# Routed experts in 39 blocks of 128 rows with double-buffered products, in place of 23 blocks of 256 rows

### Which function is being tuned?

```python
def _expert(x, w_up, w_down):                      # H = 256, F = 1024
    h = gelu(einsum('bsh,hf->bsf', x, w_up), approximate=False)
    return einsum('bsf,fh->bsh', h, w_down)
z = x                       # rows behind the two attentions, 2048 x 256
x = _layernorm(z)
shared_out = _expert(x, shared_up[0], shared_down[0])
probs = softmax(einsum('bsh,he->bse', x, router_w)) # 8 experts
top_k_prob, top_k_idx = top_k(probs, 2)
gates = einsum('bsk,bske->bse', top_k_prob, one_hot(top_k_idx, 8))
routed_out = sum(gates[..., e:e+1] * _expert(x, routed_up[e], routed_down[e]) for e in range(8))
return z + (shared_out + routed_out + x)
```

### What does the change do?

A block has 128 rows in place of 256, so there are 39 routed blocks in place of 23, and 6 shared blocks of 128 rows at the end in place of 3 of 256. An up product of a block has 48 matmuls as before, each over 128 columns in place of 256; a down product has 24 matmuls of 256 columns in place of 48. The buffers of the up products, of gelu's output and of the down products are doubled, and the waits are moved to match. In the tail two tiles are combined beside each of the later shared blocks. The core of the diff:

```diff
-RB = 2 * P
+RB = P
 ROUTED = (T * TOPK + E * (RB - 1)) // RB
-TAIL = 3
+TAIL = 6
 SHARED = NT - TAIL * RB // P
 SLOTS = (ROUTED + TAIL) * RB
...
-    A = RB // P
-    HALF = NF * RB // 2
+    NH = NF * RB
+    HALF = NH // 2
     NB = ROUTED + TAIL
     PAIRS = (ROUTED - 3) // 2
     REST = 2 + 2 * PAIRS
-    BESIDE = 4
-    assert ROUTED % 2 == 1 and TAIL >= 2
+    BESIDE = 2
+    assert ROUTED % 2 == 1 and NB % 2 == 1 and TAIL >= 4 and RB == P
     with ExitStack() as st:
         xb, s_xb = m.xb, m.s_xb
         xT = m.sb("xT", [P, 2, 2 * KC * RB], BF16, st)
-        h32 = m.sb("h32", [P, NF * RB], F32, st)
-
-        assert NT * 2 * D == 2 * 2 * NF * RB
-        hT = m.xhl[:].rearrange("p t r d -> p (t r d)").rearrange("p (b r n) -> p b r n", b=2, r=2)
-        ysb = m.sb("ysb", [P, 2, A, D], F32, st)
+        h32 = m.sb("h32", [P, 2, NH], F32, st)
+
+        assert NT * 2 * D >= 2 * 2 * NH
+        hT = m.xhl[:].rearrange("p t r d -> p (t r d)")[:, 0:4 * NH].rearrange("p (b r n) -> p b r n", b=2, r=2)
+        ysb = m.sb("ysb", [P, 2, D], F32, st)
 
         ya = (w_sb[:].rearrange("p e n -> p (e n)")[:, 0:2 * NT * TOPK * D].bitcast(F32)
               .rearrange("p (t k d) -> p t k d", k=TOPK, d=D))
-        p_x = m.pb("p_x", [P, 2, 2 * KC * RB], BF16, st)
-        p_h = m.pb("p_h", [P, NF * RB], F32, st)
-        p_y = m.pb("p_y7", [P, A, CH], F32, st)
+        p_x = m.pb("p_x", [P, 2, 4 * KC * RB], BF16, st)
+        p_h = m.pb("p_h", [P, 2, NH], F32, st)
+        p_y = m.pb("p_y7", [P, 2, CH], F32, st)
...
-                        for a in range(A):
-                            last = pe.transpose(p_x[:, r, n * RB + a * P:n * RB + (a + 1) * P],
-                                                xb[:, r, a, n * P:(n + 1) * P], m.identb[:])
+                        last = pe.transpose(p_x[:, r, n * P:(n + 1) * P], xb[:, r, 0, n * P:(n + 1) * P], m.identb[:])
                     last.then_inc(s_xt, 1)
 
...
                 def up(b, r, w0, first=False):
                     pe.wait_ge(s_xT, b + 1)
+                    if not first:
+                        pe.wait_ge(s_ge, 2 * b - 2)
                     for half in range(2):
-                        if not first:
-                            pe.wait_ge(s_ge, 2 * b + half - 1)
-                        up_products(pe, p_h, *source(w0), xT[:, r], half).then_inc(s_up, 1)
-
-                def down(b, r, w0, first=False):
-                    if not first:
-                        pe.wait_ge(s_ys, b)
+                        up_products(pe, p_h[:, r], *source(w0), xT[:, r], half).then_inc(s_up, 1)
+
+                def down(b, r, w0):
+                    pe.wait_ge(s_ys, b)
                     for half in range(2):
                         pe.wait_ge(s_hl, 2 * b + half + 1)
-                        last = down_products(pe, p_y, *source(w0), hT[:, r], half)
+                        last = down_products(pe, p_y[:, r:r + 1], *source(w0), hT[:, r], half)
                     last.then_inc(s_dn, 1)
 
...
-                def gelus(b, first=False):
+                def gelus(b, r, first=False):
                     for z in range(2):
                         half = slice(z * HALF, (z + 1) * HALF)
                         a.wait_ge(s_up, 2 * b + z + 1)
                         if not first:
-                            a.wait_ge(s_hl, 2 * b + z - 1)
-                        a.activation(h32[:, half], p_h[:, half], ACT.Gelu).then_inc(s_ge, 1)
-
-                gelus(0, first=True)
-                with a.Fori(0, NB - 1) as q:
-                    gelus(q + 1)
+                            a.wait_ge(s_hl, 2 * b + z - 3)
+                        a.activation(h32[:, r, half], p_h[:, r, half], ACT.Gelu).then_inc(s_ge, 1)
+
+                gelus(0, 0, first=True)
+                gelus(1, 1, first=True)
+                with a.Fori(0, (NB - 3) // 2) as q:
+                    for r in range(2):
+                        gelus(2 * q + 2 + r, r)
+                gelus(NB - 1, (NB - 1) % 2)
 
...
-                    v.tensor_copy(ysb[:, r], p_y[:, :, 0:D]).then_inc(s_ys, 1)
+                    v.tensor_copy(ysb[:, r], p_y[:, r, 0:D]).then_inc(s_ys, 1)
...
-                        for tiles in range(tiles, tiles + BESIDE):
-                            combine(tiles)
-                        tiles += 1
+                    if b >= ROUTED + 2:
+                        for t in range(tiles, tiles + BESIDE):
+                            combine(t)
+                        tiles += BESIDE
```

More of the change, by code:

```diff
@@ L1335, in store @@
                 def store(b, r):
-                    sp.wait_ge(s_ys, b + 1)
-                    sp.dma_start(m.y_slots[ds(b * RB, RB), :].rearrange("(a p) n -> p a n", p=P), ysb[:, r]
-                                 ).then_inc(s_yo[r], 16)
+                    sp.wait_ge(s_ys, b + 2)
+                    sp.dma_start(m.y_slots[ds(b * RB, RB), :], ysb[:, r]).then_inc(s_yo[r], 16)
                 for b in range(3):
@@ L1342, in _ @@
                     load(b + 2, b % 2)
-                with sp.Fori(0, (ROUTED - 3) // 2) as q:
+                with sp.Fori(0, PAIRS) as q:
                     for r in range(2):
@@ L1348, in _ @@
                         store(b - 1, r)
-                for b in range(ROUTED - 2, ROUTED + 1):
+                for b in range(ROUTED - 2, NB):
                     if b + 4 < NB:
@@ L1352, in _ @@
                         load(b + 4, b % 2)
-                    store(b - 1, (b - 1) % 2)
+                    if b <= ROUTED:
+                        store(b - 1, (b - 1) % 2)
                 for t in range(NT):
@@ L1407, in _ @@
                 transposes(1, 1, 0, first=True)
-                up(0, 0, weights_of(0), first=True)
+                before = weights_of(0)
+                up(0, 0, before, first=True)
                 transposes(2, 0, 1)
-                up(1, 1, weights_of(1))
+                w0 = weights_of(1)
+                up(1, 1, w0, first=True)
                 transposes(3, 1, 1)
-                down(0, 0, weights_of(0), first=True)
+                for half in range(2):
+                    pe.wait_ge(s_hl, half + 1)
+                    last = down_products(pe, p_y[:, 0:1], w, before, hT[:, 0], half)
+                last.then_inc(s_dn, 1)
                 with pe.Fori(0, PAIRS) as q:
@@ L1451, in copy_xT @@
                         v.wait_ge(s_up, 2 * b - 2)
-                    v.tensor_copy(xT[:, r, :], p_x[:, r, :]).then_inc(s_xT, 1)
+                    v.tensor_copy(xT[:, r, :], p_x[:, r, 0:2 * KC * RB]).then_inc(s_xT, 1)
                 def split(b, r, first=False):
@@ L1459, in split @@
                             v.wait_ge(s_dn, b - 1)
-                        v.tensor_copy(hT[:, r, 0, half], h32[:, half]).then_inc(s_hh, 1)
+                        v.tensor_copy(hT[:, r, 0, half], h32[:, r, half]).then_inc(s_hh, 1)
                         v.wait_ge(s_hh, 2 * b + z + 1)
-                        v.tensor_tensor(hT[:, r, 1, half], h32[:, half], hT[:, r, 0, half],
+                        v.tensor_tensor(hT[:, r, 1, half], h32[:, r, half], hT[:, r, 0, half],
                                         ALU.subtract).then_inc(s_hl, 1)
@@ L1469, in copy_y @@
                         v.wait_ge(s_yo[r], 16 * nth)
-                    v.tensor_copy(ysb[:, r], p_y[:, :, 0:D]).then_inc(s_ys, 1)
+                    v.tensor_copy(ysb[:, r], p_y[:, r, 0:D]).then_inc(s_ys, 1)
                 def add_y(b):
-                    first = SHARED + (b - ROUTED) * A
-                    xs = m.x_res[:, first * D:(first + A) * D].rearrange("p (a d) -> p a d", d=D)
+                    t = SHARED + b - ROUTED
+                    xs = m.x_res[:, t * D:(t + 1) * D]
                     v.wait_ge(s_dn, b + 1)
-                    v.tensor_tensor(xs, p_y[:, :, 0:D], xs, ALU.add).then_inc(s_ys, 1)
+                    v.tensor_tensor(xs, p_y[:, b % 2, 0:D], xs, ALU.add).then_inc(s_ys, 1)
                 def combine(t):
@@ L1486, in combine @@
                                            op0=ALU.mult, op1=ALU.add).then_inc(s_t, 1)
+                v.sem_inc(s_ys, 1)
                 copy_xT(0, 0, first=True)
@@ L1512, in _ @@
                         add_y(b - 1)
-                        for tiles in range(tiles, tiles + BESIDE):
-                            combine(tiles)
-                        tiles += 1
+                    if b >= ROUTED + 2:
+                        for t in range(tiles, tiles + BESIDE):
+                            combine(t)
+                        tiles += BESIDE
                 add_y(NB - 1)
-                v.wait_ge(s_ys, NB)
+                v.wait_ge(s_ys, NB + 1)
                 for t in range(tiles, NT):
```

### Where does the old version spend its time?

One profiled execution on the slowest core, in us unless ns is written; L12 is line 12 of the kernel. 1 busy time (PEld: TensorE's weight loads), 2 busy tenths in 40 slices (PEclk: granted clock), 3 DMA queues, 4 the chain that ended last, 5 costly groups with the idle time before them and its releaser, 6 DMA issues. The chain is left out here.

```text
span 1318.4 us, 23174 instructions
## 1 busy us (share of the span) xinstructions
PE 1114.7 (85%) x8522; PEld 702.8 (53%) x8542; DVE 912.0 (69%) x1570; ACT 504.5 (38%) x664; POOL 314.5 (24%) x192
## 2 busy tenths in 40 slices
PE   4882444299999589999999999988899999999992
PEld 2451333267676223333333333325898888888882
DVE  5669999866647689888888888813765444444454
ACT  2340222146453205566666666674312111111120
POOL 3119999800004001000000000001463000000036
PEclk9896776599999859999999999999799999999997
DMA  5075766500001737006006000001394111111124
GB/s 186 1 247 196 249 222 224 191 0 0 0 0 48 153 79 88 2 2 88 1 2 78 11 2 2 1 2 64 147 417 141 48 48 48 48 48 48 48 66 144
DMA packets 59518, 111.73 MB, mean 85 GB/s; under 512 B 6013, under 2 KB 47934, under 8 KB 55998
## 3 DMA queue, kind: packets, MB, share of 16 engines
q1 hardware_dynamic: 56382, 102.46, 26.7%
q0 software_dynamic: 3072, 8.39, 2.0%
HBM read 66.40 MB, written 44.43 MB: 84 GB/s over the span
## 5 line engine op out<-in xcount | busy, mean ns | idle before, releaser
L875 DVE TENSOR_REDUCE mx_part<-p_ring 128x1 f32<-128x512 f32 (+4 forms) x640 | 333.5, 576 | 49.5 <-PE p_ring L791 31.9
L846 ACT ACTIVATE pw<-p_st 128x1024 f32<-128x1024 f32 (+4 forms) x296 | 258.1, 919 | 165.5 <-PE p_st L762 164.6
L791 PE MATMUL p_ring<-ks,qs 96*128 96x512 bf16 (+4 forms) x640 | 200.8, 355 | 21.0 <-DMA qs<-q_parts 12.4
L762 PE MATMUL p_st<-qs,ks 98*128 98x512 bf16 (+4 forms) x592 | 158.4, 355 | 1.8 <-ACT pw L846 1.1
L791 PEld LDWEIGHTS p_ring<-ks,qs 96*128 96x128 bf16 x640 | 58.8, 98 | 189.1 <-DVE mx_part L875 138.7
L779 PE MATMUL p_acc<-pw,vg 128*32 128x512 f32 (+4 forms) x1184 | 142.3, 553 | 2.5 <-POOL pw L861 2.0
L1440 ACT ACTIVATE h<-p_h 128x1024 f32<-128x1024 f32 x52 | 53.2, 1023 | 230.9 <-PE p_h L1054 230.9
L861 POOL TENSOR_SCALAR_AFFINE_SELECT pw<-pw 128x512 f32<-128x512 f32 (+1 forms) x52 | 33.0, 634 | 402.3 <-ACT pw L846 402.3
L1054 PE MATMUL p_h<-xT,w_sb 128*128 128x256 bf16 x1104 | 124.7, 273 | 1.3 <-DVE xT L1452 0.4
L1067 PE MATMUL p_y<-w_sb,xhl 128*128 x1104 | 124.3, 273 | 0.0
L1054 PEld LDWEIGHTS p_h<-xT,w_sb 128*128 x1104 | 107.1, 98 | 16.7 <-issue 4.2
(11 more groups left out here) (159 smaller groups left out, 1418.9 us busy)
## 6 DMA issues: line engine op xcount, KB each, us to landing
w_img<-whl SPq DMA_DIRECT2D x18, 1024.0 KB, 4.9
w_sb<-w_img SPq DMA_DIRECT2D x8, 2048.0 KB, 22.3
w<-in_L_ffn_routed_up SPq DMA_DIRECT2D x8, 1024.0 KB, 6.9
w<-in_L_ffn_routed_down SPq DMA_DIRECT2D x8, 1024.0 KB, 7.5
xb<-x_slots SPq DMA_DIRECT2D x26, 256.0 KB, 2.7
x_slots<-zeros SPq DMA_DIRECT2D x23, 256.0 KB, 3.3
y_slots<-ysb SPq DMA_DIRECT2D x23, 256.0 KB, 2.2
ks<-k_parts SPq DMA_DIRECT2D x24, 208.0 KB, 7.6
```

The costliest lines, as they stand in the source:

```text
L762: last = pe.matmul(p_st[0:keys[j], pair, h, off:CH], ks[:, g % 2, hh * KT + j * P:hh * KT + j * P + keys[j]], qs[:, g % 2, hh * T + c * CH ...
L791: last = pe.matmul(bank[:, 0:w], qs[0:STACK, g % 2, h * T + i * P:h * T + (i + 1) * P], ks[0:STACK, g % 2, h * KT + k0:h * KT + k0 + w], s ...
L846: a.activation(pw[0:keys[j], n % PRING, 2 * pair:2 * pair + 2, off:CH], p_st[0:keys[j], pair, :, off:CH], ACT.Exp, scale=1.0 / 4.0).then_i ...
L875: v.reduce_max(mx_part[:, h * TPC + i % TPC, k0 // CH:k0 // CH + 1], bank[:, 0:w], AX_X).then_inc(s_taken, 1)
```

### What were the times without the change?

| what | value |
|---|---|
| time, median of 3 runs | 1323.0 us (1322.85 to 1323.21) |
| span of the profiled execution, first to last instruction | 1318.4 us |
| TensorE matmul busy | 1114.7 us, 85% of the span |
| VectorE busy | 912.0 us, 69% |
| ScalarE busy | 504.5 us, 38% |
| GpSimd busy | 314.5 us, 24% |
| mean granted TensorE clock | 0.928 of full speed |

### What was expected?

TensorE bounds the kernel before; with 128-row blocks its sequencer becomes the limit. Eighteen iterations of 16.1 us give 290 us, plus about 24 outside: 314 against 260, about 54 lost, less some overlap: 1372 us, range 1340 to 1395.

### What happened to the run time?

New time over old: 1.0391, so slower.

The changed kernel takes 1376.3 us (median, 1370.5 to 1379.5) against 1323.1 us before: 1.0391 times as long, 95% interval 1.0365 to 1.0416. The forecast was 1372 us.

The account below looks back on a forecast made before the run.

Parts of the forecast that it names:

- The products alone would take less time: Routed stretch: at the shared part's 5.52 us a 128-row block, 218 us in place of 260, about 41 us less.
- The sequencer becomes the limit: Routed blocks: working out addresses for an up keeps its 4.1 us, while TensorE needs only 2.6 us with 128 rows.
- 16.1 us for two blocks, 314 us for the stretch: Routed loop: 8.3 + 4.1 + 0.4 + 3.3 us an iteration; eighteen give 290 us, plus about 24 us outside.
- A loss of 54 us: Routed stretch: 314 us against 260, about 54 us lost, less some overlap.
- The split of the 4.1 us: Routed up: 46 ns a register operation, about 27 ns for each of 96 other instructions; a down then costs 2.0 us.
- The strongest way to the other side: Routed blocks: sequencer keeps up with shorter products, shared part's pace holds, about 1284 us; chance of faster 0.14.
- Reads of the expert table and the loop's end, 3.3 us in two blocks: Routed loop: loop end and expert loads cost 2.3 us at an iteration's top and 1.0 us in its middle.

### Why was the prediction right?

The main cause of the measured outcome is TensorE's sequencer: with routed weights it works out 48 addresses for each block, whatever the block's rows, and in 128-row blocks the sequencer needs longer for them, and for the reads of the expert table between them, than TensorE needs for the products: 8.05 us a block against 5.52 us. With all routed weights at fixed addresses the changed kernel took 1283.8 us in place of 1376.3 us.

Point by point:

- *The products alone would take less time.* Right. The forecast read the pace of 5.52 us for a 128-row block off the shared part, whose addresses are fixed, for 218 us in place of 260 us over the routed stretch. With fixed routed addresses that stretch took 220.8 us (1013.56 to 1234.36 us). So fewer padded rows are worth 39 us, and the address work, with the table reads that it lays bare, takes 95 us back: 315.8 us measured.
- *The sequencer becomes the limit.* Right. What told it ahead was that the sequencer's register operations for an up came in 4.1 us while TensorE needed 5.2 us for the up: something that is done early isn't being held back, so its own pace can be read from the record. When the products shrank to 2.7 us, the up took 4.2 us.
- *16.1 us for two blocks, 314 us for the stretch.* Measured 16.10 us and 315.8 us. The terms held one by one too: 4.1 us for the addresses of an up, 2.0 us for those of a down, and 2.2 us from the last address of a down to the first of the next up at the top of an iteration, 1.1 us in its middle, where 2.3 and 1.0 us were forecast. A loss of 54 us gives 1377 us; the 5 us that the forecast took off for overlap did not come.
- *The split of the 4.1 us* into 46 ns for a register operation and about 27 ns for every other instruction: this term was mis-sized. An operation costs about 0.125 us, and the other instructions next to nothing beside it: with 16 of 32 address operations taken from each up, two blocks took 3.99 us less, and the kernel 1299.1 us where the split had given 1347 us. The sum came out right in spite of it, because it used the measured 4.1 us whole. For the down that was luck: it has the same proportion of operations to products (16 to 24, as 32 to 48), so any split of the 4.1 us gives it 2.0 us.
- *The strongest way to the other side*, a sequencer that keeps up, for about 1284 us: it didn't come, but its price was near: with fixed addresses, where the sequencer does keep up, the kernel took 1283.8 us. The forecast's own working, 260 less 218 us, gives 42 us less and not its 41, and 1284 us is 39 us less. With fixed addresses the stretch took 2.7 us more than the 218 us, as much as 0.15 us in each of 18 pairs of blocks.
- *Reads of the expert table and the loop's end, 3.3 us in two blocks.* They count only while the sequencer is the limit. With fixed addresses they were still done, and two blocks took 11.19 us, 0.15 us over twice the shared part's pace: the sequencer had run ahead and did them while TensorE worked. What the changed kernel would gain from leaving the reads out alone wasn't tried.

Neither the double buffers nor the hand-overs between engines play a part: with the same buffers and waits, fixed addresses brought the routed stretch within 3 us of the pace of the shared part. Nor is addressing through a register slow in itself: with one register address for an up and one for a down, in place of 32 and 16, the kernel took 1284.0 us. And the 256-row kernel lost nothing to the same operations: with fixed addresses it took 1321.0 us, 0.9990 times its time (0.9977 to 1.0003). An up has 1.5 products for each address: of 256 columns they take TensorE 0.164 us, more than the 0.125 us of the address, and of 128 columns 0.084 us, less than that.

The Trainium skill, page "Perfetto Trace Analysis", section "Per-instruction lifecycle: what the profiler-reported window actually captures", says that for an instruction that the sequencer alone handles, the profile reports only the execution, and leaves out fetch, decode, waits and the semaphore's way. By that, the 46 ns in the record of an address operation is a lower bound of what it costs; the trace agrees, with a step of about 0.125 us. Which of the parts left out the other 0.08 us are, no run here shows.

### What carries over to other kernels?

Where weights or tiles are addressed through a register, count the address operations for each product and compare their pace with the products': here about 0.125 us each, against 0.056 us for a product of 128 columns and 0.109 us for one of 256. Before a block is halved, look at the engine's sequencer in the trace: the step from one start to the next was its price here, not the duration in the record, and a sequencer that finished early showed its own pace. Idle time of an engine that ended with nothing but "issue" was here the sign that the sequencer had become the limit: 31.1 us in the changed kernel, 14.1 us with 16 of the 32 addresses of an up left, and none with fixed addresses.

### What did the runs show of the hardware?

TensorE's granted clock fell twice for a short time in the routed stretch of the changed kernel, where the kernel before had a mean of 1.00. Busy times by window, the first of the two times, an up, the transposes and the start of the down behind it (window, length, busy us of PE, PEld, DVE, ACT and POOL with instructions, granted clock, DMA share, GB/s):

```profile
1089.55:1091.50 1.95, 1.95 (x23) 1.67 (x24) 0.00 (x0) 0.00 (x0) 0.00 (x0) 0.96 0.20 67
1091.50:1093.00 1.50, 1.50 (x17) 1.50 (x16) 0.36 (x1) 0.60 (x1) 0.00 (x0) 0.50 0.00 0
1093.00:1094.50 1.50, 1.50 (x17) 1.50 (x16) 0.76 (x2) 0.00 (x0) 0.00 (x0) 0.50 0.00 0
1094.50:1096.00 1.50, 1.50 (x16) 1.38 (x15) 0.77 (x2) 0.60 (x1) 0.00 (x0) 0.92 0.00 0
```

For some 3 us the clock is 0.50, the 1.2 GHz level, after iterations in which TensorE stood idle 1.4 us at the head and 0.3 us in the middle. The iterations before those two times had the same idle time at a clock of 1.00, so what set off the fall is open. The up in these rows took 4.91 us in place of 4.22 us, and yet the iteration took 16.13 us, as its neighbours did (16.08 and 16.07 us): the sequencer had gone on handing out, and the next up came without a gap. The second time, at 1202 us, an up took 4.92 us and the iteration 16.06 us. The slower clock cost nothing here, because the sequencer and not TensorE was the limit.
